# Graph layer on an 8192 x 8192 matrix: a width of kept blocks chosen for each row group, up to 19 of 24 slots held

### What is the reference?

```python
h = jnp.maximum(_layernorm(x, axis=-1), 0.0)          # x: 8192 x 64
A = adj.at[idx, idx].add(1.0)                         # adj: 8192 x 8192, float32
d = jax.lax.rsqrt(A.sum(axis=1))
A_hat = d[:, None] * A * d[None, :]
out = A_hat @ (h @ W + b)
out = (out - out.mean(axis=0)) * jax.lax.rsqrt(out.var(axis=0) + 1e-05) * gamma + beta
result = x + jax.nn.leaky_relu(out, negative_slope=0.01)
```

### Which lines change?

The constant width BAND = 4 becomes a list, one width for each row group. It is filled greedily: column by column, from the diagonal upwards, a block (g, c) is kept if none of the rows g to c would then hold more than HELD = 19 slots at its end. Worked out the list is 6, 6, 5, 4, 3, 4, 5, 6, 5, 4, 4, 4, 3, 2, 1, 0: 62 blocks, where the constant width kept 54. All other blocks above the diagonal are still loaded twice. At the end of a row up to 19 slots are held (15 before), so five of the 24 circulate. The copy of the first PSUM bank by ScalarE moves from row 6 to row 8.

```diff
-BAND = 4
 SLOTS = 24
+HELD = 19
 BANKS = 7
-AGAIN_ROWS = [2, 3, 4, 5, 6, 7, 8, 9, 10, 0, 1]
 RESTART_BANK = {0: 0, 1: 6}
-EVAC_AT = (6, 6)
+EVAC_AT = (8, 6)
...
+def kept_blocks():
+    taken, kept = [1] * G, [0] * G
+    for c in range(G):
+        for g in range(c - 1, -1, -1):
+            if all(t < HELD for t in taken[g:c + 1]):
+                for r in range(g, c + 1):
+                    taken[r] += 1
+                assert kept[g] == c - g - 1
+                kept[g] += 1
+    return kept
+
+
+BAND = kept_blocks()
+AGAIN_ROWS = [g for g in range(2, G) if g + BAND[g] < G - 1] + [0, 1]
...
 def far_pieces(g):
-    first, n = g + BAND + 1, G - 1 - BAND - g
+    first, n = g + BAND[g] + 1, G - 1 - BAND[g] - g
...
 def row_order(g):
-    order += [g] + list(range(g + 1, min(g + BAND + 1, G)))
+    order += [g] + list(range(g + 1, g + BAND[g] + 1))
...
 def make_steps():
-    again = [(g, c) for g in AGAIN_ROWS for c in range(g + BAND + 1, G)]
+    again = [(g, c) for g in AGAIN_ROWS for c in range(g + BAND[g] + 1, G)]
```

### What did one profiled run look like?

The page is one execution under the profiler, slowest core; times in us unless marked ns, Lnnn a source line. Parts: engine busy times, 40 slices in busy tenths (PEclk is TensorE's granted clock), DMA queues, the critical chain, the costliest instruction groups (busy, mean ns, idle before and its releaser), DMA issues.

```text
span 841.5 us, 11160 instructions
## 1 busy us (share of the span) xinstructions
PE 566.3 (67%) x4548; PEld 408.2 (49%) x4548; DVE 504.3 (60%) x560; ACT 160.2 (19%) x215; POOL 61.9 (7%) x62
## 2 busy tenths in 40 slices
PE   0334453544557374849596979598989899888883
PEld 0223342333445353637474758376868565444541
DVE  1483845446475859597898999899998410001003
ACT  2916753342414130211100000000000000000002
POOL 0102100000000000000010010101010300002000
PEclk9998575858687778778897989699999999999998
DMA  8999999999999999999999999999999999999993
GB/s 329 421 418 418 418 420 419 421 419 419 419 418 419 418 423 418 420 416 421 416 421 419 421 419 421 419 420 420 419 420 418 421 421 420 421 422 420 420 400 145
DMA packets 55506, 344.90 MB, mean 410 GB/s; under 512 B 6432, under 2 KB 8608, under 8 KB 20896
## 3 DMA queue, kind: packets, MB, share of 16 engines
q1 hardware_dynamic: 54688, 343.96, 99.0%
q10 hardware_dynamic: 768, 0.23, 0.1%
HBM read 342.07 MB, written 2.10 MB: 409 GB/s over the span
## 4 chain that ended last, share of the span: by engine, by line
issue 73%; DMA 13%; POOL 5%; SPq 3%; PE 3%; DVE 2%; ACT 1%; POOLq 0%; DVEq 0%; ACTq 0%
DMA tiles<-adjt_dram 13%; POOL dinv L422 2%; PE acc L469 2%; SPq L396 2%; SPq L404 2%; POOL y L426 1%; POOL rstd L418 1%; DVE tiles L704 1%; ACT tiles L571 1%; PE acc L502 0%; ACT tiles L562 0%; PE dps L487 0%; DVE var L656 0%; DVE racc L614 0%; ACT tiles L556 0%
## 5 line engine op out<-in xcount | busy, mean ns | idle before, releaser
L469 PE MATMUL acc<-tiles,y 128*64 128x256 f32 x4096 | 499.3, 401 | 80.2 <-DMA tiles<-adjt_dram 58.4
L469 PEld LDWEIGHTS acc<-tiles,y 128*64 128x64 f32 x4096 | 345.9, 145 | 212.7 <-DMA tiles<-adjt_dram 82.2
L614 DVE TENSOR_TENSOR racc<-tiles,racc 128x1024 f32<-128x1024 f32 x284 | 334.1, 1226 | 43.4 <-DMA tiles<-adjt_dram 34.3
L571 ACT ACTIVATE tiles<-tiles 128x1536 f32<-128x1536 f32 (+3 forms) x84 | 129.2, 1539 | 226.8 <-DMA tiles<-adj_dram 226.8
L479 PE MATMUL dps<-cst,racc 128*128 128x1 f32 x128 | 26.7, 330 | 121.2 <-DVE racc L627 121.2
L479 PEld LDWEIGHTS dps<-cst,racc 128*128 128x128 f32 x128 | 25.4, 295 | 129.4 <-DVE racc L627 126.8
L676 DVE TENSOR_TENSOR tiles<-acc,racc 128x256 f32<-128x256 f32 x16 | 6.7, 416 | 131.4 <-PE acc L469 131.4
L614 DVE TENSOR_TENSOR racc<-tiles 128x1024 f32<-128x1024 f32 x32 | 38.4, 1235 | 61.7 <-DMA tiles<-adjt_dram 58.7
L422 POOL TENSOR_TENSOR dinv<-deg,power 128x4 f32<-128x4 f32 x16 | 20.5, 1279 | 539.1 <-DVE deg L636 351.6
L577 ACT ACTIVATE deg<-dps,cst 128x4 f32<-128x4 f32 x5 | 1.3, 263 | 242.4 <-PE dps L479 242.4
L627 DVE TENSOR_TENSOR racc<-racc,tiles 128x512 f32<-128x512 f32 x64 | 44.3, 692 | 3.3
(11 more groups left out here) (38 smaller groups left out, 137.5 us busy)
## 6 DMA issues: line engine op xcount, KB each, us to landing
tiles<-adjt_dram SPq DMA_DIRECT2D x240, 1024.0 KB, 24.7
tiles<-adj_dram SPq DMA_DIRECT2D x44, 768.0 KB, 21.7
tiles<-adj_dram SPq DMA_DIRECT2D x31, 1024.0 KB, 23.6
tiles<-adjt_dram SPq DMA_DIRECT2D x32, 512.0 KB, 21.4
tiles<-x_dram SPq DMA_DIRECT2D x1, 2048.0 KB, 10.6
tiles<-adj_dram SPq DMA_DIRECT2D x4, 512.0 KB, 20.9
tiles<-xt_dram SPq DMA_DIRECT2D x2, 1024.0 KB, 27.0
out_dram<-tiles SPq DMA_DIRECT2D x8, 256.0 KB, 2.1
```

What stands on the lines that cost most here:

```text
L469: mm = nc.tensor.matmul(row[F * h:F * (h + 1), :], y[:, RB * u["c"] + k, :], tile(ld)[:, k, HALF * h:HALF * (h + 1)], start=opens and k == ...
L571: last = nc.scalar.activation(piece(ld)[:, r], piece(ld)[:, r], ACT.Copy, accum_out=farpart[:, g % 2, k + r, at:at + 1])
L614: nc.vector.tensor_tensor(part, tile(ld)[:, 2 * a:2 * a + 2], other[:, 2 * a:2 * a + 2], ALU.add).then_inc(summed, 1)
```

### How fast was the old version?

| | before |
|---|---|
| time, median of 3 | 843.81 us |
| the profiled execution, own time | 843.27 us |
| its span in the profile | 841.5 us |
| TensorE (PE) matmul busy | 566.3 us, 67% |
| VectorE (DVE) busy | 504.3 us, 60% |
| ScalarE (ACT) busy | 160.2 us, 19% |
| GpSimd (POOL) busy | 61.9 us, 7% |
| moved by DMA | 344.90 MB, mean 410 GB/s |

### What was expected?

The prediction took the matrix-loading queue, at work for 99.0% of the span, as the bound: 843.8 us less 20.0 us for eight saved loads plus 3 us of dry queue gives 826.8, say 826.5 us; range 823 to 835 us.

### What happened to the run time?

The edit saved 1.8% of the run time.

The kernel with the change takes 828.63 us (median of 4 runs, 828.0 to 828.99) against 843.76 us (843.53 to 843.87). The ratio is 0.9821, 95% interval 0.9806 to 0.9836: 15.1 us less, or 1.8%, which is clear of the noise, though less than 2%. In the profiled executions the span falls from 841.5 to 825.8 us, 15.7 us.

The account below looks back on a forecast made before the run.

Parts of the forecast that it names:

- the chance of 0.95: Whole kernel: the prediction's chance that the change makes it faster, against 0.02 for no change and 0.03 for slower.
- What the change saves: Load queue, mostly at the end in the second readings: 8 block loads fewer, 8.39 MB at 420 GB/s, 20.0 us.
- What it costs in slack: Load queue with 5 circulating slots instead of 9: it runs dry for about 3 us in all.
- Where the slack is lost: Ends of rows 3 to 11: the queue runs dry for some tenths of a us up to 1 us at each.
- The stronger loss that the prediction feared: Queue stands still 3 us at each of nine row ends: 27 us lost, about 851 us; chance of slower 0.03.
- the longest wait for a slot: Kernel before: 11.7 us, set beside row 8's end, where freeing a slot was put at 11 to 13 us against 12.5.
- one product of "about 2.3 us": End of row 8: after y is scaled at 382.6 us, one product of about 2.3 us frees the first held slot.
- The bound on VectorE: Rows 0, 1, 2, 6, 7 and 8: eight blocks' sums move from ACT, 2.36 us each, 19 us, into idle time.

### Why was the prediction right, and where its reasons were off?

The forecast was 826.5 us with a range of 823 to 835 us; measured were 828.63 us against 843.76 us, 15.1 us less. (A slot is the on-chip room for one 512 x 512 block; SyncE's queue loads the blocks in an order fixed ahead, and each load waits until its slot is free.) The gain is 1.6 to 1.9% (95% interval). If "faster" is to mean at least 2%, the chance of 0.95 that the prediction gave it was too high.

- **What the change saves: right.** The prediction took eight block loads off a queue that is full, 8.39 MB at 420 GB/s, 20.0 us. With eight second readings of the kernel before cut to almost nothing, and slots and order left alone, the time fell by 19.1 us, from 843.31 to 824.24 us. At most 17 slots held and the sums of rows 0 and 1 shortened, with no gap in the queue, gave 10.0 us for four loads. This is the main cause of the measured outcome: each block of 1 MB that is not read again takes 2.4 to 2.5 us off a kernel whose load queue is full from 42 to 800 us.
- **What it costs in slack: right in kind, short in size.** The prediction put 3 us on a queue that runs dry. With the loads alone taken away the time is 19.1 us less, with the change 15.1 us less: the cost is about 4 us.
- **Where the slack is lost: wrong.** The prediction spread it over the ends of rows 3 to 11, where five of 24 slots circulate, some tenths of a us up to 1 us each. Between 140 and 400 us, over the ends of rows 3 to 8, the queue stayed at 419 to 421 GB/s. It lost 3.3 us behind row 1, which the prediction didn't name, and 3.1 us between 400 and 500 us, around the ends of rows 9 and 10. That the sum came close is in part luck: a loss that it had at nothing, behind row 1, stood in for small ones that didn't come. The stronger loss that the prediction feared, 3 us at each of nine rows' ends, didn't come either.
- **A row put in the wrong place.** The prediction set the longest wait for a slot, 11.7 us, beside the end of row 8. In the trace of the kernel before it stands behind row 1; from 360 to 400 us, around row 8's end, the longest wait for a product was 3.7 us. So the trace before already pointed at row 1. The prediction also took 20 us from a load's issue to its landing, where the page has a median of 24.7 us for a whole block (17.9 us with the change).
- **Row 1: a late sum and an early need.** Rows 0 and 1 now keep six blocks each instead of four, so four more blocks are summed by VectorE while it also does the layer norm of x. The 512 rows y of group 1 were scaled at 114.6 us (112.4 before). From 116 to 120 us the queue had little to move (182 GB/s), as the next load in its fixed order wanted a slot that only a product with this y releases. That load comes after 11 MB of row 2's loads instead of 13. With nine adds of rows 0 and 1 cut to 64 of 512 columns, y came at 100.4 us, the stretch of 100 to 140 us was at 420 GB/s, and the time was 825.99 us. With at most 17 slots held the need came after 10 MB, the gap grew to 6.7 us and the kernel took 839.85 us; the shortened adds on top of it gave 833.47 us. So the cap on held slots doesn't give the size of this gap: the lower cap made it larger. (The shortened adds also free the slots that wait for a sum alone a little sooner. The loads that stood in the gap waited for a product.) That the earlier need weighs more than the later y, 5.0 us against 2.2, is an estimate from the plan; no run moved the need by itself.
- **Rows 9 and 10: TensorE at half clock with five slots.** The prediction went from y to one product of "about 2.3 us" that frees a slot held for it. In the plan the slots wanted first are others, those of the next row's first blocks, which VectorE's adds free. These adds stand behind the degree of the row, and in row 10 a product stands ahead of that degree. TensorE had nothing to do for 8.8 to 11.8 us near the end of rows 9 and 10, its granted clock was 0.50 of 2.4 GHz, that is 1.2 GHz, and the product ahead of row 10's degree took 3.68 us. VectorE waited 2.50 us for that degree, and the first two adds of the next row came late. The Trainium skill, "TensorE: Matmul & The Clock Gate", section "HAM oscillation — how this bites in real kernels", describes this pattern, a wait for data that sends the engine back to its lower clock for the next burst; the trace agrees, with 1.95 us for the same product where matmuls on constants filled 7.5 us of the wait. That kernel took 826.23 us, about 2 us less, and lost 1.2 us instead of 3.1 between 400 and 500 us; up to 0.9 us of the gain lies between 100 and 140 us and isn't the clock's. With 30 matmuls in each wait they lasted 12.9 us, put the degree off themselves, and gained nothing (828.28 us). The low clock is there before the change too (the same product took 3.68 us and VectorE waited 3.18 us for the degree, yet the queue was at 419 GB/s); only with 19 slots held is there too small a store of loads to cover it. With at most 17 held the queue stayed at 419 GB/s. What makes the 1.2 us that are left wasn't tried.
- **The bound on VectorE: right in sum, wrong in place.** It got 8 blocks more to sum, and its busy time rose from 504.3 to 523.1 us, 18.8 us, where the prediction had 19. In the stretches from 504 us on the queue ran at 419 to 421 GB/s all the same. But the prediction held that the adds of rows 0, 1 and 2 do no harm, as VectorE is busy for 53.8 of 84 us. That share is from 210 to 294 us, where those rows have long passed, and a share doesn't say when a sum ends: in row 1 the later sum is part of the gap. (Nine blocks move to VectorE in the rows it names; row 4 gives one back.)

Why rows 3 to 8 didn't lose and 9 and 10 did wasn't tried by itself. In the plan the first two or more loads of each row from 4 to 9 are far pieces, which ScalarE frees at once; row 10 begins with one such piece and row 11 with none. That is argued from the order of the loads, not shown.

### What carries over to other kernels?

When one queue is full, price a saved load at its transfer time, and then look for each place where an in-order queue meets its first load that needs a late result: compare the bytes queued ahead of it with the time of that result, since that, and not the number of free buffers alone, decides whether the queue stops. Here the queue's longest wait for a product before the change, 11.7 us and still free, stood where the gap came. Look at the start of the kernel by itself, where another stage shares the engine that makes the result. Where TensorE has idled before it frees a buffer or gives a sum (here for 8.8 us, and the product behind it took 3.68 us instead of 1.95), take its durations at the lower clock.

### What did the runs show that was not expected?

- The gaps between 100 and 140 us and between 400 and 500 us add up to 6.4 us, but the time lost against the loads alone is 4 us. Part of the rest shows at the end of the second readings, where the rate doesn't stop at once: the mean busy share of the 16 DMA engines falls with it over several slices, so some finish later than others. Rates in 40 equal slices (1.55 us each) of the last 62 us, before and after:

```profile
GB/s 407 423 418 423 428 418 423 423 418 412 423 423 418 418 418 423 423 423 418 423 423 418 418 412 317 259 243 227 122 21 0 0 11 0 0 181 383 382 374 33
```

```profile
GB/s 418 412 423 423 423 423 423 423 418 423 428 407 418 423 423 423 423 418 423 418 423 423 407 428 423 423 381 254 222 90 0 0 0 0 0 114 381 381 377 102
```

  Before, the rate decays over six slices, after over four: about 2 us that come back. A gap may let the engines that lag catch up. But with at most 17 held, which had the largest gap, the idle time of this stretch was as long as before, so that is open.
- With the filled waits, an added matmul of 256 columns that always wrote the same 64 partitions took 0.43 us (12.90 us for 30), where the matmuls of a product, which alternate between the two halves, take 0.24 us each (1.95 us for 8), both at full clock. This is why 30 of them were too many. That the alternation makes the difference wasn't tried.
- y of row 9 took 1.38 us on GpSimd in place of 0.61 us, in both kernels, while VectorE's adds ran beside it. The Trainium skill, "SBUF — State Buffer", section "SBUF: two separate sides", states that VectorE and GpSimd hold a shared pair of ports exclusively; the timeline of the kernel with the change agrees, as the pair of adds that ran beside it took 2.78 instead of 2.36 us. In the kernel with 22, 17 and 18 added matmuls the adds began almost when y was done, and y took 0.61 us.
